# The last two batches' steps in one written order, and bias products over 128 rows

## The chip, the cores and the metric

One core of a Trainium2 chip runs the whole program. The metric is the device time of one execution in microseconds, lower is better. Engines are named as in the profile: PE is TensorE (PEld its weight loads), DVE is VectorE, ACT is ScalarE, POOL is GpSimd, SP is the queue that issues most DMAs.

## The reference

The function is a small vision tower on four images (batches), each cut into 256 patches of 320 values, with a class token ahead of them: 257 tokens of 256 features per batch. It has two layers. Layer 0 is an attention with 16 heads and a gated feed-forward part. Layer 1 is a linear attention and a mixture of experts. Every part works on a layer norm of the running sum and adds its result to it. The mixture is what the change is about:

```python
hs = einsum('bsd,ndf->nbsf', x, sw1) + sb1          # shared expert, every token
shared_out = einsum('nbsf,nfd->bsd', swiglu(hs), sw2) + sb2.sum(0)
probs = softmax(x @ gate_w + gate_b)                # 8 routed experts
topk_probs, topk_idx = top_k(probs, 2)
hr = einsum('bsd,edf->ebsf', x, rw1) + rb1          # routed experts
out_e = einsum('ebsf,efd->ebsd', swiglu(hr), rw2) + rb2
return shared_out + (out_e weighted by the chosen probabilities)
```

`swiglu` halves its argument and multiplies silu of the first half with the second. Everything is float32.

## The kernel before

Each engine has its own program, and all programs walk one list of steps, `walk()` (L196). The list comes from `timetable()` (L133), which gives every step a due time out of the table `AT` (L103); the steps are sorted by it. A step such as `("sa", 2)` means something on several engines: TensorE computes a product, ScalarE or VectorE takes it out of PSUM. Every engine meets the steps in the same order and runs its own instructions strictly in that order. Semaphores count finished steps, so a wait names the step that it waits for. PSUM is three double banks that rotate over the large steps and two single banks that rotate over the small ones (L209 to L212): a product waits until the step three (or two) earlier in its ring has been taken out.

The steps of the mixture, for batch b, are these.

- `ln 3`, `xm`, `gl`, `gate`: ScalarE normalises the batch (L1011), TensorE turns it to feature-major (L648) and ScalarE copies it to `XM` (L1028), TensorE multiplies with the gate weights (L836), ScalarE copies the 8 rows of logits (L1067), TensorE turns them back (L843); VectorE takes the maximum off and ScalarE the Exp (L1157).
- `cwT`: ten short VectorE instructions (L1540 to L1561) find the two chosen experts of each token, `mk`, and add them to a running count.
- `rk`, `eb`, `ls`: TensorE counts each token's place within its expert (L850 to L856); VectorE makes the indicator matrices `EB` and `RB` (L1574 to L1589; POOL makes `EB` for the first three batches), TensorE multiplies them to lists of token numbers and weights by slot (L865), and VectorE adds the list to `acc`. `eb` of a batch begins only when `ls` of the batch before is multiplied, since `RB` is one buffer.
- `sa`, `sb`, `sd`: the shared expert: two up products (L888), Silu on ScalarE into `es`, the gated product on VectorE (L1346), and the down product (L899 and L901) that VectorE adds to `X` (L1647), from where SP stores the batch to the output.
- `tot`, `pick`: after the last batch TensorE sums the counts, VectorE works out which expert owns each of 24 tiles of 128 slots (L1608 to L1632) and TensorE picks the token numbers of each tile (L873), which VectorE turns into row indices `idb`.

Then comes a loop over the 24 tiles. POOL fetches the 128 token rows of a tile by indirect DMA (L1283), three tiles ahead. TensorE turns them (L910), starts the up product with a bias product (L919: the tile's indicator `one` against the bias rows `bh`, 40 rows deep) and adds the weight products (L922), turns the gated result (L931), and does the same down (bias L939, weights L942). ScalarE does the Silu and scales the result by the slot's weight (`Y`, L1192), and POOL adds `Y` to the output or to a second sum by indirect DMA (L1304). At the end the second sum is added to the output. The bias of `sd` is also a product 40 rows deep (L899: ones against the shared bias).

Of the kernel before, what the change touches and what calls it, by code (L numbers as in the profile page):

```python
# [30 lines left out]
TC = 86  # L31
# [27 lines left out]
SLOTS = 128  # L59
# [73 lines left out]
def timetable():  # L133

    lag = AT["LAG"]
    for name, step in (
            ("s_tok0", ("tok", 0)), ("s_tokd0", ("tokd", 0)), ("s_rot", ("rot",)), ("s_split0", ("split", 0)),
# [9 lines left out]
        yield AT[name], step  # L147
    for i in range(2 * B):
        for n in range(12):
            yield 12 * i + n, ("p1", i, n)  # L150
            yield 12 * i + n + lag + 0.1, ("p2", i, n)
        yield 12 * i + AT["mT"], ("mT", i)
        if i >= 3:
            yield 12 * i - 25 + lag + 0.15, ("stk", i)
        for g in range(2):
            at = 12 * i + 6 * g + lag
            for t in range(NC):
                yield at + AT[f"pv{t}"], ("pv", i, g, t)
            yield at + AT["norm"], ("pvn", i, g)
            yield at + AT["norm"], ("osplit", i, g)  # L160
    for b in range(2, B):
        for name, step in (("ln0", ("ln", 0, b)), ("xt0", ("xt", 0, b)), ("q", ("q", b)), ("qs", ("qsplit", 2 * b)),
                           ("lat", ("lat", b)), ("k", ("k", b)), ("ks", ("qsplit", 2 * b + 1)), ("v", ("v", b))):
            yield 24 * (b - 1) + AT[name] - 0.05, step
    for b in range(B):
        at = 24 * b + lag + AT["wo"]
        yield at, ("wo", b)
        yield at, ("st", 1, b)
        at = AT["FFN_LAST"] if b == B - 1 else AT["FFN"] + b * AT["FFN_STEP"]
        for name, step in (("ln1", ("ln", 1, b)), ("xf", ("xf", b)), ("mix", ("mix", b)), ("mixl", ("mixl", b)),  # L170
                           ("r", ("r", b)), ("fk", ("fk", b)), ("fkl", ("fkl", b)), ("kv", ("kv", b)),
                           ("kv", ("st", 2, b))):
            yield at + AT[name], step
        at = AT["LAYER1"] + b * AT["LAYER1_STEP"]
        for name, step in (("ln2", ("ln", 2, b)), ("xt2", ("xt", 2, b)), ("q1", ("q1", b)), ("q1", ("k1", b)),
                           ("v1", ("v1", b)), ("v1", ("sq", b)), ("ke", ("ke", b)), ("ke", ("qe", b)),
                           ("kT", ("kT", b)), ("z", ("z", b)), ("kvm", ("kvm", b)), ("zn", ("zn", b)),
                           ("o", ("o", b)), ("o", ("o1split", b)), ("o1l", ("o1l", b)), ("wo1", ("wo1", b)),
                           ("wo1", ("st", 3, b)), ("ln3", ("ln", 3, b)), ("xm", ("xm", b)),
                           ("gl", ("gl", b)), ("gate", ("gate", b)), ("cwT", ("cwT", b)), ("rk", ("rk", b)),  # L180
                           ("eb", ("eb", b)), ("ls", ("ls", b))):
            yield at + AT[name], step
        at = AT[f"SH{b}"]
        yield at, ("sa", b)
        yield at + 0.1, ("sb", b)
        yield AT[f"SD{b}"], ("sd", b)
    yield AT["tot"], ("tot",)
    yield AT["pick"], ("pick",)
    yield AT["fill"], ("fill",)
    for p in range(2, 6):  # L190
        yield AT[f"W{p}"], ("split", p)
    for n in range(2):
        yield AT[f"L{n}"], ("load", n)


def walk():  # L196

    for _, step in sorted(timetable(), key=lambda entry: entry[0]):
        yield step


# [37 lines left out]
def tower(nc, xp, w_tok, rows, cls_rows, consts, weights, experts, biases, zeros, out):  # L239
# [33 lines left out]
    sb(g0, "room_n", [128, 2 * NC * D])  # L273
    xst = sb(g0, "xst", [128, 2, 2, SLOTS])
    hst = sb(g0, "hst", [128, 2, 2, SLOTS])
    one = sb(g0, "one", [40, 4, SLOTS], F32R)
    g0.close()
    sb(ctx, "room0", [128, size0])

# [120 lines left out]
    def home(e, a, n):  # L400
        return Wall[:, HOMES[e] + a:HOMES[e] + a + n]

    bh = sb(ctx, "bh", [40, N_BIAS], F32R)
    onr = sb(ctx, "onr", [40, TC], F32R)
    XM = sb(ctx, "XM", [128, B, 2, TP])
    es = sb(ctx, "es", [128, 2, 2, TP])
    glf = sb(ctx, "glf", [NE, TP])
# [19 lines left out]
    tQ = sb(ctx, "tQ", [TL, TILES])  # L427
    tc = sb(ctx, "tc", [TL, TILES])
    sel = sb(ctx, "sel", [KINDS, TILES])
    own = sb(ctx, "own", [40, TILES])  # L430
    tab = sb(ctx, "tab", [1, TILES], I32)
    cws = sb(ctx, "cws", [128, TILES])
    vac = sb(ctx, "vac", [128, TILES])
# [57 lines left out]
    def cc(name):  # L491
        a, n = C_COLS[name]
        return cst[:, a:a + n]
# [31 lines left out]
    def _(sp):  # L525
        def load_piece(p):
            if p >= 2:
                sp.wait_ge(w_lo, p - 1)
            n = piece(p)[0]
            if p < len(PIECES):  # L530
                a = W_COLS[PIECES[p][0]][0]
                sp.dma_start(stage[:, p % 2, 0:n], weights[:, a:a + n]).then_inc(s_stage[p % 2], 16)
            else:
                sp.dma_start(stage[0:40, p % 2, 0:n], biases).then_inc(s_stage[p % 2], 16)

        def store_qk(r):
            b, k = r // 2, r % 2
# [427 lines left out]
    def _(act):  # L965
# [9 lines left out]
        for step in walk():  # L975
            kind = step[0]
            if kind == "split":
# [8 lines left out]
                if p == 5:  # L986
                    act.wait_ge(v_free, FREE_NO["wo", B - 1] + 1)
                if p == len(PIECES):
                    act.activation(hi, stage[0:40, p % 2, 0:n], ACT.Copy).then_inc(w_hi, 1)
                else:  # L990
                    act.activation(hi, stage[:, p % 2, 0:n], ACT.Copy).then_inc(w_hi, 1)
            elif kind in ("tokd", "st"):
# [161 lines left out]
            elif kind == "gate":  # L1154
                b = step[1]
                act.wait_ge(v_free, FREE_NO[step] + 1)
                act.activation(ge[:, b % 2], glog[:, :, :], ACT.Exp).then_inc(ge_ok, 1)  # L1157
            elif kind == "sa":
                b = step[1]
                u = full(step)  # L1160
                if b >= 2:
                    act.wait_ge(v_full, V_NO["sd", b - 2] + 1)
                for m in range(2):
                    ins = act.activation(es[:, b % 2, m], u[:, m, 0:TP], ACT.Silu, bias=cc("b1")[:, m:m + 1])
                ins.then_inc(a_free, 1)
                if b == 1:
                    act.preload_act_table_set("natural_log_exp_and_others")

        def copy_rows(t):
# [143 lines left out]
    def _(dve):  # L1313
# [25 lines left out]
        def split(hi, lo, src, semaphore):  # L1339
            link(dve.tensor_copy(hi, src))  # L1340
            dve.tensor_tensor(lo, src, hi.bitcast(F32), ALU.subtract).then_inc(semaphore, 1)

        def hidden(n, u, bias, cols):

# [10 lines left out]
        for step in walk():  # L1355
# [207 lines left out]
            elif kind == "rk":  # L1563
                b = step[1]
                u = full(step)
                dve.wait_ge(run_ok, b + 1)
                counts = u[0:TC, 0, 0:NC * NE].rearrange("p (t e) -> p t e", e=NE).unsqueeze(1).broadcast_to([TC, 2, NC, NE])
                dve.tensor_tensor(pk2[:, :, :, :], which[:, :, :, :], counts, ALU.mult).then_inc(v_free, 1)
                dve.wait_ge(v_free, FREE_NO[step] + 1)
# [29 lines left out]
                    dve.tensor_tensor(acc[:, :, :], acc[:, :, :], found, ALU.add).then_inc(v_free, 1)  # L1599
            elif kind == "tot":  # L1600
                u = full(step)

                def rl(name):
                    a, n = R_COLS[name]
                    return row[:, a:a + n]

                w3 = tw[:, 0:NE * PLACES].rearrange("p (e j) -> p e j", j=PLACES)
                dve.tensor_tensor(w3, u[0:TL, 0, 0:NE].unsqueeze(2).broadcast_to([TL, NE, PLACES]),  # L1608
                                  rl("full").unsqueeze(1).broadcast_to([TL, NE, PLACES]), ALU.is_gt).then_inc(v_free, 1)
# [11 lines left out]
                link(dve.tensor_reduce(tQ[:, :], tF[:, :, :], AX, ALU.add))  # L1621
                link(dve.scalar_tensor_tensor(tc[:, :], tE[:, :], float(PLACES), rl("tile"), ALU.mult, ALU.add))
                link(dve.tensor_tensor(tc[:, :], tc[:, :], tQ[:, :], ALU.subtract))
                dve.tensor_scalar(own[:, :], tE[0:40, :], cc("expert")[0:40, :], None, ALU.is_equal)
                dve.tensor_scalar(sel[:, :], tc[0:KINDS, :], cc("kind")[0:KINDS, :], None, ALU.is_equal).then_inc(tab_ok, 1)
                link(dve.tensor_scalar(tQ[0:1, :], tE[0:1, :], NE - 1.0, None, ALU.min))
                b3 = [1, TILES, NE]
                link(dve.tensor_tensor(tF[0:1, :, :], tQ[0:1, :].unsqueeze(2).broadcast_to(b3),
# [20 lines left out]
        def expert_row(t):  # L1649

            if t >= 4:
                dve.wait_ge(down_done, t - 3)
            dve.tensor_scalar(one[:, t % 4, :], cc("ones")[0:40, :], own[:, t:t + 1], None, ALU.mult).then_inc(one_ok, 1)

        for n in range(2):
            dve.wait_ge(s_row3[n], 32)
# [19 lines left out]
def _layout(x, cls_tok, w):  # L1676
# [40 lines left out]
    for e in range(NE + 1):  # L1717
        experts[e, :, 0:4 * D] = halves(w1[e])
        experts[e, :, 4 * D:EXPERT] = halves(w2[e])
    biases = np.zeros((40, N_BIAS), f)  # L1720
    for at in (0, 32):
        biases[at:at + NE, 0:2 * D] = w["L1_ffn_rb1"]
        biases[at:at + NE, 2 * D:3 * D] = w["L1_ffn_rb2"]
# [61 lines left out]
```

## Time and profile before

| | us |
|---|---|
| median of 3 runs | 555.9 (554.54 to 557.53) |
| the profiled execution | 555.55 |
| its span, first to last instruction | 553.6 |
| PE busy | 449.4 (81% of the span) |
| DVE busy | 264.7 (48%) |
| ACT busy | 219.6 (40%) |
| POOL busy | 177.6 (32%) |

A row of a timeline gives the start in us from the span's start, the duration, the engine, the line, the operation, what is written and read with partitions and columns, and a count where like instructions were merged; the bracket says how long the engine stood idle before it and what ended that. A matmul's duration in a timeline includes its way through the array, so the distance between starts tells what one costs in a stream. A row of the chain of waits gives start, time on the chain, engine, tile and line. A row of a table of stretches gives the stretch, its length, and then the busy time and the instruction count of PE, PEld, DVE, ACT and POOL, the granted TensorE clock as a share of full speed, the DMA share and GB/s.

### The profile page before, as it was taken

What the parts mean: (1) busy time and instruction counts of PE and PEld (TensorE: products, weight loads), DVE (VectorE), ACT (ScalarE), POOL (GpSimd) and SP (SyncE); (2) the same over time, 40 slices, a digit from 0 to 9 for tenths busy, and PEclk for the clock granted to TensorE, in tenths of its full rate; (3) what the DMA queues carried; (4) which work ended last, traced back from release to release, by engine and by line L of the source; (5) the groups of instructions that cost most, each with busy time, mean ns of one, the idle gap of its engine ahead of it and who ended that gap; (6) DMA issues with size and microseconds to landing.
All of it is one profiled execution on the core that took longest, in us unless ns stands there. A gap on an engine that the chain in (4) does not pass through costs nothing.

```text
span 553.6 us, 7171 instructions
## 1 busy us (share of the span) xinstructions
PE 449.4 (81%) x2468; PEld 313.8 (57%) x2468; DVE 264.7 (48%) x638; ACT 219.6 (40%) x450; POOL 177.6 (32%) x266
## 2 busy tenths in 40 slices
PE   4376379779899798968659999979977899999980
PEld 3164256456555554837458997859655455555540
DVE  5723675735565557373654464675554222222210
ACT  0222225646345456467446846633300122222220
POOL 9822331213121621031224011232101246656551
PEclk9857678969657856877687999977987999999995
DMA  8328342332303130000040026000000223433435
GB/s 225 106 77 152 105 144 79 60 60 79 60 1 60 54 59 1 2 1 0 1 171 2 2 102 260 20 11 10 20 19 30 72 53 57 67 66 59 66 37 87
DMA packets 16888, 35.11 MB, mean 63 GB/s; under 512 B 2100, under 2 KB 12900, under 8 KB 16028
## 3 DMA queue, kind: packets, MB, share of 16 engines
q1 hardware_dynamic: 12038, 27.31, 18.1%
q0 software_dynamic: 4816, 7.35, 8.1%
q8 instruction: 20, 0.33, 0.2%
q14 instruction: 14, 0.11, 0.1%
HBM read 24.96 MB, written 11.86 MB: 67 GB/s over the span
## 4 chain that ended last, share of the span: by engine, by line
PE 27%; DVE 10%; issue 7%; POOL 7%; DMA 6%; ACT 4%; POOLq 0%; DVEq 0%; ACTq 0%
PE unit L621 4%; DMA second_sum<-Y,idb 3%; PE unit L622 3%; PE unit L623 3%; PE unit L888 3%; PE unit L901 3%; POOL xs L1283 2%; DMA tower_out<-Y,idb 2%; POOL second_sum L1304 2%; POOL tower_out L1304 2%; PE unit L922 1%; DVE st L1332 1%; DVE xm L1455 1%; PE unit L790 1%; PE unit L865 1%
## 5 line engine op out<-in xcount | busy, mean ns | idle before, releaser
L1412 DVE TENSOR_REDUCE mx<-unit 86x2 f32<-86x514 f32 x96 | 63.8, 686 | 36.9 <-PE unit L717 36.2
L1101 ACT ACTIVATE P<-unit 86x516 f32<-86x516 f32 x96 | 55.1, 588 | 31.0 <-PE unit L734 30.7
L717 PE MATMUL unit<-Kst,Qst 128*86 128x258 f32 x192 | 53.9, 381 | 12.3 <-DVE mx L1412 4.8
L734 PE MATMUL unit<-Qst,Kst 128*86 128x258 f32 x192 | 51.5, 362 | 11.8 <-DVE mx L1412 8.1
L717 PEld LDWEIGHTS unit<-Kst,Qst 128*86 128x86 f32 x192 | 30.4, 202 | 41.0 <-ACT P L1101 16.6
L922 PE MATMUL unit<-Wall,xst 128*128 x96 | 47.6, 618 | 0.0
L734 PEld LDWEIGHTS unit<-Qst,Kst 128*86 128x86 f32 x192 | 32.0, 201 | 22.6 <-DVE mx L1412 13.1
L744 PE MATMUL unit<-P,Vt 86*32 86x258 f32 (+1 forms) x384 | 42.2, 528 | 2.4 <-DVE of L1434 1.8
L1665 DVE TENSOR_TENSOR gsl<-unit,esl 128x256 f32<-128x256 f32 x24 | 10.2, 425 | 65.4 <-ACT esl L1186 65.4
L648 PE MATMUL unit<-cst,xn 86*128 86x86 f32 x96 | 12.4, 278 | 31.5 <-ACT xn L1011 27.7
L1255 POOL TENSOR_TENSOR dre<-den,rec 128x258 f32<-128x258 f32 x16 | 12.0, 750 | 80.5 <-ACT rec L1047 80.5
L1283 POOL DMA_INDIRECT xs<-token_rows,idb x24 | 23.8, 991 | 42.3 <-DVE idb L1637 27.5
L995 ACT ACTIVATE lnv<-mv,eps 86x3 f32<-86x3 f32 x20 | 5.9, 296 | 77.5 <-DVE mv L1335 77.5
L1224 POOL TENSOR_TENSOR nwt<-rst 86x3 f32<-86x3 f32 x20 | 4.4, 218 | 83.4 <-ACT rst L997 83.3
L648 PEld LDWEIGHTS unit<-cst,xn 86*128 86x128 f32 x96 | 10.1, 166 | 34.6 <-ACT xn L1011 24.3
L675 PE MATMUL unit<-wts,xps 112*86 112x256 f32 x72 | 21.4, 466 | 7.8 <-DMA xps<-patches 7.8
L942 PE MATMUL unit<-Wall,hst 128*128 x96 | 27.1, 405 | 0.0
L1186 ACT ACTIVATE esl<-unit 128x256 f32<-128x256 f32 x24 | 9.2, 384 | 44.0 <-PE unit L922 44.0
L1011 ACT ACTIVATE xn<-X,mrs,rstd 86x256 f32<-86x256 f32 x48 | 25.0, 593 | 3.5 <-POOL mrs L1235 3.5
L922 PEld LDWEIGHTS unit<-Wall,xst 128*128 128x128 f32 x96 | 16.3, 189 | 17.4 <-issue 17.4
L1304 POOL DMA_INDIRECT tower_out<-Y,idb x12 | 19.0, 1583 | 21.2 <-ACT Y L1192 17.1
L1259 POOL TENSOR_TENSOR ql<-qf,qh 128x516 fp32r<-128x516 f32 x8 | 10.3, 1283 | 43.6 <-ACT qh L1090 43.6
(266 smaller groups left out, 1082.8 us busy)
## 6 DMA issues: line engine op xcount, KB each, us to landing
Wall<-experts SPq DMA_DIRECT2D x9, 768.0 KB, 7.2
qk_scratch<-qh SPq DMA_DIRECT2D x8, 258.0 KB, 2.5
qk_scratch<-ql SPq DMA_DIRECT2D x8, 258.0 KB, 2.5
Qst<-qk_scratch SPq DMA_DIRECT2D x8, 258.0 KB
Kst<-qk_scratch SPq DMA_DIRECT2D x8, 258.0 KB
stage<-weights SPq DMA_DIRECT2D x3, 512.0 KB, 3.7
xps<-patches SPq DMA_DIRECT2D x4, 338.6 KB, 10.2
second_sum<-zeros SPq DMA_DIRECT2D x1, 1160.0 KB, 5.7
```

The lines of the kernel that those rows point to most:

```text
L621: pe.matmul(dst, lh, rh, start=first, stop=False)
L648: ins = pe.transpose(u[:, c, tok(t)], src[:, t, 128 * c:128 * c + 128], cc("ident")[0:TC, 0:TC])
L717: ins = pe.matmul(u[0:TC, j, 0:TP], Qst[i % 3][:, h, tok(n // 4)], Kst[i % 3][:, h, :], start=True, stop=True)
L734: ins = pe.matmul(u[0:TC, j, 0:TP], Kst[i % 3][:, h, tok(t)], Qst[i % 3][:, h, :], start=True, stop=True)
L744: ins = pe.matmul(u[32 * j:32 * j + 32, 0, 0:TP], Vt[b % 2][0:kn, t, 8 * (i % 2) + 4 * g + j, :], P[0:kn, g, 4 * t + j, :], start=t == 0, ...
L922: ins = pe.matmul(dst, xst[:, t % 2, c], Wall[:, 2 * D * c:][:, bass.ds(at, 2 * D)], start=False, stop=c == 1)
L942: ins = pe.matmul(dst, hst[:, t % 2, c], Wall[:, 4 * D + D * c:][:, bass.ds(at, D)], start=False, stop=c == 1)
L1011: ins = act.activation(xn[:, b % 2, t, :], X[:, b, t, :], ACT.Identity, bias=mrs[:, n, t:t + 1], scale=rstd[:, n, t:t + 1])
L1101: act.activation(P[:, g, k:k + 2, :], u[0:TC, :, 0:TP], ACT.Exp, scale=HD ** -0.5).then_inc(a_free, 1)
L1283: pool.indirect_dma_start(xs[:, t % 3], None, xrows, bass.IndirectOffsetOnAxis(ap=idb[:, t:t + 1], axis=0)).then_inc(s_xs[t % 3], 16)
L1304: pool.indirect_dma_start(second if t % 2 else out, bass.IndirectOffsetOnAxis(ap=idb[:, t:t + 1], axis=0), Y[:, t % 3], None, compute_op=A ...
L1412: dve.tensor_reduce(mx[:, i % 2, n // 4, a:a + 2], u[0:TC, :, 0:T], AX, ALU.max).then_inc(v_free, 1)
```

## The change

Three things change. First, 28 steps of the last batches get their place from a written list, `TAIL`, that overrides their due times; the rest of the walk keeps its order. Second, the step `tot` is cut in two: the part that works out offsets for TensorE's register (`tab`) becomes a step of its own after `ls` of batch 3. ScalarE's early load of the table for Exp moves from behind `sa` of batch 1 to behind `sa` of batch 0. Third, the bias products get 128 rows instead of 40: the bias array, `bh`, `onr`, `one` and `own` become 128 partitions tall, with zeros in the added rows, and the load of the biases grows from 160 KB to 512 KB.

```diff
+TAIL = [("cwT", 2), ("sa", 0), ("sb", 0), ("ls", 1), ("rk", 2), ("eb", 2), ("ln", 3, 3), ("xm", 3), ("gl", 3),
+        ("gate", 3), ("cwT", 3), ("sd", 0), ("rk", 3), ("eb", 3), ("ls", 2), ("sa", 1), ("sb", 1), ("tot",),
+        ("ls", 3), ("tab",), ("sa", 2), ("sb", 2), ("pick",), ("sd", 1), ("sa", 3), ("sb", 3), ("sd", 2), ("sd", 3)]
+PLACE = {step: 160.0 + 0.25 * n for n, step in enumerate(TAIL)}
...
-    for _, step in sorted(timetable(), key=lambda entry: entry[0]):
+    for _, step in sorted(timetable(), key=lambda entry: PLACE.get(entry[1], entry[0])):
...
-    one = sb(g0, "one", [40, 4, SLOTS], F32R)
+    one = sb(g0, "one", [128, 4, SLOTS], F32R)
...
-    bh = sb(ctx, "bh", [40, N_BIAS], F32R)
-    onr = sb(ctx, "onr", [40, TC], F32R)
+    bh = sb(ctx, "bh", [128, N_BIAS], F32R)
+    onr = sb(ctx, "onr", [128, TC], F32R)
...
-    own = sb(ctx, "own", [40, TILES])
+    own = sb(ctx, "own", [128, TILES])
...
-                sp.dma_start(stage[0:40, p % 2, 0:n], biases).then_inc(s_stage[p % 2], 16)
+                sp.dma_start(stage[:, p % 2, 0:n], biases).then_inc(s_stage[p % 2], 16)
...
-                if b == 1:
+                if b == 0:
                     act.preload_act_table_set("natural_log_exp_and_others")
...
+                if b == 0:
+                    link(dve.memset(own[:, :], 0.0))
...
                 dve.tensor_scalar(sel[:, :], tc[0:KINDS, :], cc("kind")[0:KINDS, :], None, ALU.is_equal).then_inc(tab_ok, 1)
+            elif kind == "tab":
+                dve.wait_ge(tab_ok, 1)
                 link(dve.tensor_scalar(tQ[0:1, :], tE[0:1, :], NE - 1.0, None, ALU.min))
...
-            dve.tensor_scalar(one[:, t % 4, :], cc("ones")[0:40, :], own[:, t:t + 1], None, ALU.mult).then_inc(one_ok, 1)
+            dve.tensor_scalar(one[:, t % 4, :], cc("ones"), own[:, t:t + 1], None, ALU.mult).then_inc(one_ok, 1)
...
-    biases = np.zeros((40, N_BIAS), f)
+    biases = np.zeros((128, N_BIAS), f)
```

From the step `gate` of batch 2 on, the order before was: sa 0, sb 0, ls 1, ln 3 3, cwT 2, xm 3, gl 3, sa 1, rk 2, sb 1, eb 2, gate 3, sa 2, sd 0, sb 2, ls 2, cwT 3, rk 3, eb 3, sa 3, sd 1, sb 3, tot, ls 3, pick, sd 2, sd 3.

## Rows read from the trace of the kernel before

**Rows 1.** Timeline of PE, waits in the last batches' steps
```profile
388.27 1.04 PE L836 MATMUL unit<-XM,cst 128*8 128x258 f32 x4 [0.69 <-ACT XM L1028]
...
407.55 0.33 PE L850 MATMUL unit<-mk,cst 86*86 86x24 f32 x2 [3.17 <-DVE mk L1553]
...
423.73 1.05 PE L873 MATMUL unit<-sel,acc 72*128 72x24 f32 x4 [3.19 <-DVE acc L1599]
```
**Rows 2.** Chain of waits from 397 to 427 us
```profile
397.42 0.28 PE unit L899
397.69 1.02 PE unit L901 x4
...
400.02 1.74 PE unit L888 x8
...
404.76 0.18 DVE gs L1540
...
408.64 3.29 PE unit L888 x8
...
418.66 0.15 DVE tw L1608
...
425.21 1.93 PE unit L901 x4
```
**Rows 3.** Table of stretches: around the short wait, behind the second long one
```profile
385.00:404.00 19.00, 18.31 (x114) 14.31 (x113) 9.80 (x33) 7.24 (x13) 2.62 (x2) 1.00 0.06 18
...
423.70:430.00 6.30, 6.27 (x17) 3.55 (x18) 0.52 (x3) 0.00 (x0) 3.10 (x3) 0.55 0.16 47
```
**Rows 4.** Timeline of PE, one tile of the expert loop
```profile
455.18 0.38 PE L910 MATMUL unit<-cst,xs 128*128 128x128 f32 x2
455.49 0.50 PE L919 MATMUL unit<-bh,one 40*128 40x512 f32 x1
455.93 1.99 PE L922 MATMUL unit<-Wall,xst 128*128 x4
457.75 0.38 PE L931 MATMUL unit<-cst,gsl 128*128 128x128 f32 x2
458.06 0.38 PE L939 MATMUL unit<-bh,one 40*128 40x256 f32 x1
458.37 1.13 PE L942 MATMUL unit<-Wall,hst 128*128 x4
459.33 0.38 PE L910 MATMUL unit<-cst,xs 128*128 128x128 f32 x2
```
**Rows 5.** Timelines of PE and PEld, loads ahead of and beside matmuls
```profile
350.91 0.28 PE L623 MATMUL unit<-Wqh,XTl 128*86 128x256 f32 x1
351.02 0.60 PE L790 MATMUL unit<-q1f,rbd 128*128 128x258 f32 x2
...
350.91 0.30 PEld L790 LDWEIGHTS unit<-q1f,rbd 128*128 128x128 f32 x2
...
393.88 0.20 PEld L843 LDWEIGHTS unit<-cst,glf 8*86 8x86 f32 x3 [0.34 <-issue]
...
397.62 0.66 PEld L901 LDWEIGHTS unit<-Wall,es 128*86 128x86 f32 x4
```
**Rows 6.** Timelines of ACT and DVE, steps of batch 3
```profile
383.18 1.28 ACT L1164 ACT_TABLE_LOAD   x1
385.21 1.58 ACT L1011 ACTIVATE xn<-X,mrs,rstd 86x256 f32<-86x256 f32 x3
...
411.22 0.95 DVE L1589 TENSOR_TENSOR RB<-at,row 86x768 f32<-86x768 f32 x1
```
**Rows 7.** Groups by line of POOL from 455.4 to 513.6 us
```profile
L1283 POOL DMA_INDIRECT xs<-token_rows,idb x14 | 13.8, 988 | 4.3 <-issue 4.3
L1304 POOL DMA_INDIRECT second_sum<-Y,idb x7 | 11.1, 1586 | 8.9 <-ACT Y L1192 6.4 <-DMA tower_out<-Y,idb 2.6
```
**Rows 8.** The page's DMA issues
```profile
stage<-weights SPq DMA_DIRECT2D x3, 512.0 KB, 3.7
```

More of the change, by code:

```diff
@@ L187, in timetable @@
     yield AT["tot"], ("tot",)
+    yield AT["tot"], ("tab",)
     yield AT["pick"], ("pick",)
@@ L988, in _ @@
                 if p == len(PIECES):
-                    act.activation(hi, stage[0:40, p % 2, 0:n], ACT.Copy).then_inc(w_hi, 1)
+                    act.activation(hi, stage[:, p % 2, 0:n], ACT.Copy).then_inc(w_hi, 1)
                 else:
@@ L1341, in split, with rl @@
             dve.tensor_tensor(lo, src, hi.bitcast(F32), ALU.subtract).then_inc(semaphore, 1)
+        def rl(name):
+            a, n = R_COLS[name]
+            return row[:, a:a + n]
         def hidden(n, u, bias, cols):
@@ L1601, in _ @@
                 u = full(step)
-                def rl(name):
-                    a, n = R_COLS[name]
-                    return row[:, a:a + n]
                 w3 = tw[:, 0:NE * PLACES].rearrange("p (e j) -> p e j", j=PLACES)
@@ L1623, in _ @@
                 link(dve.tensor_tensor(tc[:, :], tc[:, :], tQ[:, :], ALU.subtract))
-                dve.tensor_scalar(own[:, :], tE[0:40, :], cc("expert")[0:40, :], None, ALU.is_equal)
+                dve.tensor_scalar(own[0:40, :], tE[0:40, :], cc("expert")[0:40, :], None, ALU.is_equal)
                 dve.tensor_scalar(sel[:, :], tc[0:KINDS, :], cc("kind")[0:KINDS, :], None, ALU.is_equal).then_inc(tab_ok, 1)
+            elif kind == "tab":
+                dve.wait_ge(tab_ok, 1)
                 link(dve.tensor_scalar(tQ[0:1, :], tE[0:1, :], NE - 1.0, None, ALU.min))
```

## The prediction

> **What bounds the kernel now.** I read the busy table by stretches first, then the chain of waits from 376 us to the end, then the timelines of single engines in the two places that the change touches. Up to the gate product of batch 2 (380 us) the walk is as before, so only two stretches count: the last batches' steps, from 380 us to the loop's first turn at about 436, and the expert loop behind them. The drain behind the loop (the last scatters and the final addition) keeps its form.
>
> In the first stretch the chain runs over TensorE, with two long holes: it waits 3.17 us for the chosen experts of batch 3 and 3.19 us for the last list, and 0.69 us for the copy ahead of the gate logits [rows 1]. Behind each long hole the same products are dearer: eight L888 records take 1.74 us in one place and 3.29 right behind the hole, four L901 records 1.02 and 1.93 [rows 2]. The granted clock behind the second hole averages 0.55 of full speed, so most of that stretch ran at 1.2 GHz [rows 3]; around the 0.69 us wait it was 1.00 [rows 3].
>
> In the loop TensorE has no idle time, and one tile lasts from 455.18 to 459.33, 4.15 us [rows 4]. POOL has slack: its rows per tile are a fetch (0.99), a scatter (1.59) and 0.30 us between two DMAs, so 3.18 us with two such gaps (4.3 us over 14 fetches) [rows 7]. Whatever TensorE saves per tile, down to 3.18, comes off 24 times.
>
> **What a bias product costs, and what 128 rows change.** A bias product of 256 columns is followed by the next start after 0.28 us (L899) [rows 2]. A product of the same kind (float32 rounded, 256 columns) but 128 rows deep is followed after 0.11 us (L623 to L790) [rows 5], and there the next weights, 128 rows, are loaded from 350.91, while L623 still runs. Behind a bias product they are not: the load of L901 starts at 397.62, 0.27 us after the bias product's start, and its first product on the chain at 397.69, and PEld stands idle before the 8-row load of L843 in the same way [rows 5]. So what is lost stands at each change between a product of few rows and one of 128, on both sides. That it isn't the wait in front of the product: the row taken here is the second of the three bias products of an `sd`, which by the code waits for nothing, and it pays. That it isn't the change of number format: L623 to L790 is one, and hides its load.
>
> The price of a new bias product lies between 0.11 us (256 columns, 128 rows) and what is paid today (0.28 to 0.43). I take 0.12, and 0.24 for 512 columns, as the row of 128 rows is the same operation; the neighbours lose their exposed load too. Float32 products of 256 columns cost 1.74 / 8 = 0.2175 each in an undisturbed stream [rows 2].
>
> The Trainium skill (TensorE: Matmul & The Clock Gate, LDWEIGHTS (loading the stationary operand)) says that a weight load's time goes by its columns, and that 32 rows take as long as 128. By that alone the added rows would be worth nothing in the loop; this is the second rival below. The rows above show the load's duration in line with it, but its start moved.
>
> **The sum for the loop**, by tile, with today's starts [rows 4] and the unit prices above:
> - L919: 0.44 today (455.49 to 455.93), 0.24 after: 0.20
> - L939: 0.31 (458.06 to 458.37), 0.12: 0.19
> - L922: 1.82, 8 x 0.2175 = 1.74: 0.08
> - L942: 0.96, 4 x 0.2175 = 0.87: 0.09
> - L910 and L931, two turns of 128 columns each, 0.31 today, 2 x 0.11 = 0.22 after: 2 x 0.09 = 0.18
>
> That is 0.74 us, a tile of 3.41 us, still above POOL's 3.18, so TensorE stays the bound. 24 x 0.74 = 17.8 us. What is late next: POOL with 0.23 us to spare. A tile's rows are fetched behind the scatter of six tiles earlier; two tiles of TensorE time (6.8 us) stand against about 0.9 us to `Y` and POOL, 1.59 + 0.30 + 0.99, and the landing, so about 3 us are left for a landing. The ends for the loop: 0 (today's price) and 24 x 0.97 = 23 us (POOL's 3.18).
>
> **The sum for the last batches.** TensorE's waits and cold stretches go, and smaller ones come:
> - the 3.17 us wait for `mk` of batch 3 goes. The chain gate 3, `cwT` 3 now has `sd` 0 beside it. The chain from the gate product takes about 1 us for logits and Exp (an estimate) and 407.55 - 404.76 = 2.79 us for `cwT` [rows 1, 2]; `sd` 0 lasts 3 x (0.12 + 0.87) = 2.97. A wait of 0.8 is left: +2.4
> - the 3.19 us wait for `acc` goes: between `tot` and `pick` stand `ls` 3, `sa` 2 and `sb` 2, at least 2 x 1.74 us and the list product. VectorE needs 423.73 - 418.66 = 5.07 us for everything from `tot`'s first instruction to `pick`, and 1.4 us of that, `tab`, moves behind `acc`: +3.2
> - the eight L888 records behind the first hole at full clock: 3.29 - 1.74 = +1.55
> - two cold groups of L901 in `sd` 2: 2 x (1.93 - 1.02) = +1.8; `pick` itself at twice the clock, 1.05 to about 0.55: +0.5
> - 12 bias products of `sd`: 0.28 + 1.02 - 0.12 - 0.87 = 0.31 each: +3.7
>
> Against this:
> - ScalarE's table load (1.28 us) now stands between `sa` 0's Silu and the layer norm of batch 3, which starts 1.28 us later than at 385.21 and ends at 388.1 [rows 6]. Of that `rk` 2, moved ahead of `xm` 3, covers most: -0.4
> - `xm`, `gl` and `gate` of batch 3 now stand side by side. The 0.69 us wait of `gl` stays [rows 1]; `gate` has a like wait for the copy of its 8 rows, between 0 and 0.69, that `sa` 1 covered before: -0.45
>
> Sum: 2.4 + 3.2 + 1.55 + 1.8 + 0.5 + 3.7 - 0.85 = 12.3 us.
>
> The tightest new place is `ls` 3: `eb` 3 can begin only when `ls` 2 is multiplied, and takes from 408.64 (counts ready) to 412.17 today, 3.5 us [rows 2, 6]; `sa` 1 and `sb` 1, 2 x 1.74 = 3.48, and `tot` cover just that. If VectorE is late there by a microsecond, TensorE waits that microsecond, and `pick` follows.
>
> At nothing I cost: the clearing of `own` (one short VectorE instruction, where VectorE waits for TensorE's counts); `one` over 128 partitions (its 128 columns stay, and it is made a tile ahead, beside the up product before); the larger bias load. That one is issued at mid-kernel and first read some 96 us later; in SP's queue the stack loads of a later head group stand behind it, and the price is between 0 and the 3.7 us that a 512 KB load takes [rows 8], with several microseconds before those stacks are used. SP's stores and POOL's steps keep their order; stores of the first batches are issued earlier. `idb` is ready two `sd` and more before the loop, so the first fetches, waited for nowhere today, stay hidden.
>
> **Forecast.** The profiled execution took 555.55 us. 555.55 - 17.8 - 12.3 = 525.45; it lay 0.35 under the median of the runs, so 525.8.
>
> **Rivals.**
> - POOL paces the loop. If the scatter's wait for `Y` and for the scatter of two tiles earlier adds two more gaps of 0.30, a tile takes 3.78 and the loop gains 24 x 0.37 = 8.9: 555.55 - 12.3 - 8.9 + 0.35 = 534.7. For it: only 0.23 us apart, and a fetch's landing close behind. Against: back-to-back DMAs at 0.30 already include waits.
> - 128 rows bring nothing. The loop keeps 4.15 and `sd` its price; the longer `sd` 0 covers the 0.8 us wait: gain 12.3 - 3.7 + 0.8 = 9.4, 546.5. Against it: the loads of rows 5. This is what the rule of the Trainium skill cited above would make of the change.
> - The order only moves the holes: the chain over VectorE holds TensorE as long at `ls` 3 or `gate` 3 as at `rk` 3 and `pick` today, the clock falls there, and only `sd`'s 3.7 is gained: 555.55 - 3.7 - 17.8 + 0.35 = 534.4. For it: `ls` 3's cover is exact to 0.1 us; three waits within 4 us around `gate` 3 might cost the clock.
> - Slower: the loop's clock falls to 1.2 GHz, because TensorE then waits for POOL in each tile. A tile of 3.41 would take 6.8, 24 x 2.67 = 64 us more: 555.9 - 12.3 + 64 = 608. It decides only if the waits come near the 3 us after which the clock fell; waits of 0.69 left it.
>
> **How the numbers follow.** Forecast 68%, POOL 15%, no gain from rows 9%, moved holes 6%, slower 2%. The forecast's own range is 520 to 531. From 519 (loop at POOL's pace, 24 x 0.97 = 23 us instead of 17.8) to 536 both middle rivals are in and about 2 in 10 are out. A measurement of this kernel can tell about 0.5% (2.8 us); all cases but the last are faster by more: 0.96, same 0.02, slower 0.02.
>
> **What would show it.** Right: L922 to L922 in the loop 3.4 us apart, PEld loads of L922 and L901 starting before the bias product is over, POOL's wait for `Y` shrunk to some 0.2 us a tile; no wait of 3 us on PE between 380 us and the loop, granted clock 1.0 there; the loop's first turn at about 423 us. Wrong: loads behind L919 still at its end (second rival), TensorE idle in each tile ahead of L910 (first), a wait ahead of `ls` 3 with a cold stretch behind it (third).

## The result and the profile after

The median after is 532.2 us (528.4 to 539.0), of before on the same chip 555.2 (554.1 to 557.5); the ratio is 0.955, 95% interval 0.951 to 0.960. The execution that was profiled took 532.12 us with a span of 529.6, against 555.55 and 553.6 before. The forecast of 525.8 was 6.4 us too low: 532.2 lies above the 520 to 531 that the prediction called its own range, and inside its wider 519 to 536. Executions more than 1.5% above the fastest of the same kernel are slow ones and are left out of ratios and of the times that are compared below: 539.0 of after, two with rows alone (539.5 and 540.9), one with 72 rows (531.4).

Most lines of TensorE, ScalarE and POOL are numbered 7 higher in after: L926 is L919 of before. Three marks cut the span of both kernels: the turn of batch 2's gate logits (where the new order begins), the loop's first turn, and TensorE's last product.

| stretch, us | before | after | gained | forecast |
|---|---|---|---|---|
| start to gate turn of batch 2 | 379.69 | 381.86 | -2.2 | 0 |
| from there to the loop's first turn | 56.06 | 45.10 | 11.0 | 12.3 |
| loop, first turn to last product | 100.12 | 84.10 | 16.0 | 17.8, with the drain |
| drain, to the end of the span | 17.73 | 18.54 | -0.8 | 0 |

The steady loop came out near the forecast. The timelines of PE and of PEld in the kernel after (start, duration, line, tile, shape):

```profile
451.26 0.38 PE L917 MATMUL unit<-cst,xs 128*128 128x128 f32 x2
451.40 0.48 PE L926 MATMUL unit<-bh,one 128*128 128x512 f32 x1
451.72 1.88 PE L929 MATMUL unit<-Wall,xst 128*128 x4
453.44 0.38 PE L938 MATMUL unit<-cst,gsl 128*128 128x128 f32 x2
453.57 0.36 PE L946 MATMUL unit<-bh,one 128*128 128x256 f32 x1
453.77 1.03 PE L949 MATMUL unit<-Wall,hst 128*128 x4
454.64 0.38 PE L917 MATMUL unit<-cst,xs 128*128 128x128 f32 x2
```
```profile
451.37 0.19 PEld L926 LDWEIGHTS unit<-bh,one 128*128 128x128 f32 x1
451.48 0.43 PEld L929 LDWEIGHTS unit<-Wall,xst 128*128 128x128 f32 x2
```

A tile takes 3.38 us (451.26 to 454.64) where it took 4.15 [rows 4]. The bias product L926 is followed after 0.32 us and L946 after 0.20 (0.44 and 0.31 before); L929 takes 1.72, L949 0.87, the two turns 0.14 and 0.13. The two PEld rows show why: the first weights of L929 begin to load at 451.48, 0.08 us behind the start of the bias product, which still streams. PEld in a tile of before, whose bias product started at 440.27:

```profile
440.27 0.18 PEld L919 LDWEIGHTS unit<-bh,one 40*128 40x128 f32 x1 [0.17 <-issue]
440.69 0.30 PEld L922 LDWEIGHTS unit<-Wall,xst 128*128 128x128 f32 x2 [0.24 <-issue]
```

There the load of the bias rows begins only with its own product, and the load behind it 0.42 us later.

But some turns wait for their rows. PE at the late turns, and POOL at the first scatter, in the kernel after:

```profile
433.36 0.44 PE L917 MATMUL unit<-cst,xs 128*128 128x128 f32 x2 [0.78 <-DMA xs<-token_rows,idb]
444.46 0.44 PE L917 MATMUL unit<-cst,xs 128*128 128x128 f32 x2 [0.77 <-DMA xs<-token_rows,idb]
468.58 0.44 PE L917 MATMUL unit<-cst,xs 128*128 128x128 f32 x2 [0.29 <-DMA xs<-token_rows,idb]
489.60 0.44 PE L917 MATMUL unit<-cst,xs 128*128 128x128 f32 x2 [0.56 <-DMA xs<-token_rows,idb]
```
```profile
439.70 1.63 POOL L1311 DMA_INDIRECT tower_out<-Y,idb  x1 [8.06 <-DMA tower_out<-X]
441.63 1.00 POOL L1290 DMA_INDIRECT xs<-token_rows,idb  x1 [0.30 <-issue]
```

The brackets name what ended the idle time. POOL's first scatter adds into the output and so waits for the store of batch 3 to the same rows; the fetch of 441.63, whose rows TensorE lacks at 444.46, stands behind that scatter in POOL's program.

In the last batches the two waits of over 3 us are gone. What came in their place, PE in the kernel after:

```profile
390.44 0.66 PE L655 MATMUL unit<-cst,xn 86*128 86x86 f32 x6 [1.12 <-ACT xn L1018]
391.79 1.89 PE L843 MATMUL unit<-XM,cst 128*8 128x258 f32 x4 [0.69 <-ACT XM L1035]
394.14 0.39 PE L850 MATMUL unit<-cst,glf 8*86 8x8 f32 x3 [0.47 <-ACT glf L1074]
394.46 0.52 PE L906 MATMUL unit<-bh,onr 128*86 128x256 f32 x1
394.77 1.91 PE L908 MATMUL unit<-Wall,es 128*86 128x256 f32 x4
...
399.36 0.27 PE L857 MATMUL unit<-mk,cst 86*86 86x24 f32 x2
```

And the table of stretches (length, busy time and instructions of PE, PEld, DVE, ACT and POOL, granted clock, DMA share, GB/s):

```profile
390.00:394.00 4.00, 2.55 (x10) 0.87 (x10) 1.95 (x8) 1.27 (x3) 2.62 (x2) 0.69 0.09 24
394.00:398.00 4.00, 3.86 (x13) 2.74 (x14) 2.82 (x11) 1.59 (x3) 0.00 (x0) 0.50 0.15 47
398.00:404.00 6.00, 6.00 (x49) 5.48 (x48) 2.42 (x12) 0.00 (x0) 0.00 (x0) 0.97 0.05 15
404.00:427.00 23.00, 21.73 (x120) 17.95 (x118) 13.17 (x39) 2.52 (x6) 3.13 (x3) 1.00 0.13 39
```

Three short waits stand in a row, 1.12, 0.69 and 0.47 us, with little work between them. In this stretch the granted clock falls: L843 takes 1.89 us behind the first two waits, where the same product took 1.04 before [rows 1], and from 394 to 398 the clock is 0.50, which is 1.2 GHz, though TensorE hardly idles there. `sd` 0 runs in it: 4.90 us from L906 to the next step (394.46 to 399.36).

### The profile page after: what moved, and what is told of

It is laid out like the page before. It is cut to its first block, busy times and chain, and to the rows that moved or that the text cites. A ratio compares the mean times of both kernels' runs of the same rounds, so it can differ in the third digit from the quotient of the medians.

```text
span 529.6 us, 7173 instructions
## 1 busy us (share of the span) xinstructions
PE 425.7 (80%) x2468; PEld 311.0 (59%) x2468; DVE 265.1 (50%) x639; ACT 219.9 (42%) x450; POOL 177.3 (33%) x266
## 4 chain that ended last, share of the span: by engine, by line
PE 33%; DVE 10%; DMA 6%; ACT 5%; issue 4%; POOL 1%; POOLq 0%; DVEq 0%; ACTq 0%
PE unit L929 5%; PE unit L628 4%; PE unit L630 4%; PE unit L629 4%; PE unit L949 2%; PE unit L908 2%; DMA tower_out<-X 2%; DMA xs<-token_rows,idb 2%; DVE st L1339 2%; DMA second_sum<-Y,idb 1%; PE unit L895 1%; ACT xn L1018 1%; DVE xm L1466 1%; PE unit L872 1%; PE unit L797 1%
## 5 line engine op out<-in xcount | busy, mean ns | idle before, releaser
L724 PE MATMUL unit<-Kst,Qst 128*86 128x258 f32 x192 | 55.4, 390 | 14.7 <-DVE mx L1423 5.3
L929 PE MATMUL unit<-Wall,xst 128*128 x96 | 45.1, 592 | 0.0
L655 PEld LDWEIGHTS unit<-cst,xn 86*128 86x128 f32 x96 | 10.8, 176 | 35.4 <-ACT xn L1018 24.9
L929 PEld LDWEIGHTS unit<-Wall,xst 128*128 128x128 f32 x96 | 18.3, 191 | 12.5 <-issue 11.5
L682 PE MATMUL unit<-wts,xps 112*86 112x256 f32 x72 | 19.9, 441 | 6.8 <-DMA xps<-patches 6.8
L949 PE MATMUL unit<-Wall,hst 128*128 x96 | 24.7, 380 | 0.0
```

Of the source, the lines that this page charges most:

```text
L655: ins = pe.transpose(u[:, c, tok(t)], src[:, t, 128 * c:128 * c + 128], cc("ident")[0:TC, 0:TC])
L724: ins = pe.matmul(u[0:TC, j, 0:TP], Qst[i % 3][:, h, tok(n // 4)], Kst[i % 3][:, h, :], start=True, stop=True)
L929: ins = pe.matmul(dst, xst[:, t % 2, c], Wall[:, 2 * D * c:][:, bass.ds(at, 2 * D)], start=False, stop=c == 1)
L949: ins = pe.matmul(dst, hst[:, t % 2, c], Wall[:, 4 * D + D * c:][:, bass.ds(at, D)], start=False, stop=c == 1)
```

## The experiments

**Each half alone.** The first keeps the order of before and makes only the bias rows 128 deep (the diff, against before); the second is after with the same tiles 40 deep again.

```diff
-    one = sb(g0, "one", [40, 4, SLOTS], F32R)
+    one = sb(g0, "one", [128, 4, SLOTS], F32R)
...
-    bh = sb(ctx, "bh", [40, N_BIAS], F32R)
-    onr = sb(ctx, "onr", [40, TC], F32R)
+    bh = sb(ctx, "bh", [128, N_BIAS], F32R)
+    onr = sb(ctx, "onr", [128, TC], F32R)
```

> The kernel before with only the bias products 128 rows deep, in the old order of the last batches. Theory (a product of few rows makes the loads on both its sides wait): a tile of the loop falls from 4.15 to about 3.38 us as in the changed kernel, the sd groups from 1.30 to 0.98, the holes of 3.2 us stay: 24 x 0.77 = 18.5 minus what POOL gives back, plus about 3.7: 555.2 - 20 = 535. Rival (the loop's gain in the changed kernel came from the new order, by a clock or a DMA that falls differently): the tile stays near 4.15, 551 or more. Prefix: if the first step that the change touches (gate of batch 2) again starts 2 us later than before, the 512 KB load is to blame; if it scatters, nothing is.

> The changed kernel with bias products 40 rows deep again, so the new order alone. Theory: the tile goes back to 4.15 us, the last batches keep most of their gain; from gate of batch 2 to the loop's first turn 56.1 us before, 45.1 with both parts, about 48 here: 555.2 - 8 = 547. Rival (order does nothing by itself, the holes move): above 551.

Before measured 557.7 us on that chip. Rows alone: 530.5 and 534.1 us. Order alone: 550.3 us, ratio 0.988 (0.981 to 0.995). From gate turn to first turn, rows alone take 52.78 us and order alone 48.55, against 56.06: they gain 3.28 and 7.51, in sum 10.8 of the 11.0 that both together gain. With rows alone the two long holes stay; PE there:

```profile
405.03 0.33 PE L850 MATMUL unit<-mk,cst 86*86 86x24 f32 x2 [3.17 <-DVE mk L1553]
420.31 1.05 PE L873 MATMUL unit<-sel,acc 72*128 72x24 f32 x4 [3.19 <-DVE acc L1601]
```

So the order takes the holes away and the rows shorten the products, each by itself. In whole times rows alone stand as far below before as after does, so what the order adds to the rows is read from the profiled executions: from the gate turn to the end of the span before takes 173.9 us, rows alone 154.0, order alone 171.5, both 147.7. In the loop and the drain order alone lost 5.1 us (122.96 against 117.85): its first two tiles ran at the lower level. PE in the kernel with order alone, and the stretch around it:

```profile
430.02 3.78 PE L929 MATMUL unit<-Wall,xst 128*128 x4
434.88 3.78 PE L929 MATMUL unit<-Wall,xst 128*128 x4
439.87 1.98 PE L929 MATMUL unit<-Wall,xst 128*128 x4
```
```profile
431.00:439.00 8.00, 8.00 (x14) 3.37 (x13) 0.61 (x2) 1.07 (x3) 0.95 (x1) 0.50 0.20 68
```

TensorE had waited 1.04 us for `X` and 1.25 us behind it just before; with 128 rows the second of these is 0.42 us and the clock stayed at 1.00. But before, with 40 rows, waits nearly as long at the same place and kept its clock; its PE, and two stretches of 1 us around it:

```profile
437.35 0.43 PE L910 MATMUL unit<-cst,xs 128*128 128x128 f32 x2 [1.17 <-issue]
```
```profile
436.00:437.00 1.00, 0.19 (x2) 0.00 (x0) 0.09 (x1) 0.38 (x1) 0.54 (x1) 1.00 0.13 35
438.00:439.00 1.00, 1.00 (x3) 0.49 (x3) 0.00 (x0) 0.21 (x1) 0.94 (x1) 1.00 0.59 146
```

So what decides that the clock falls at this place stays open, and so does why the second wait is longer with 40 rows.

**How many rows.** After with 64 and with 72 rows in place of 128.

```diff
-    bh = sb(ctx, "bh", [128, N_BIAS], F32R)
-    onr = sb(ctx, "onr", [128, TC], F32R)
+    bh = sb(ctx, "bh", [64, N_BIAS], F32R)
+    onr = sb(ctx, "onr", [64, TC], F32R)
```

> The changed kernel with bias products 64 rows deep. Theory A (the array is used in a different height up to 64 rows, and a change of height is what exposes the loads): like 40 rows, a tile of 4.15 us, time about 547 as e2. Theory B (cost grows with the missing rows): a tile near 3.9. Theory C (any size that is a full multiple of 32 hides): a tile of 3.38, time as the changed kernel, 530 to 533.

> The changed kernel with bias products 72 rows deep. Theory A (a height above 64 rows is the same use of the array as 128): a tile of 3.38 us, time as the changed kernel, 528 to 533. Theory B (cost grows with the missing rows): a tile near 3.8, 541. Theory C (only multiples of 32 hide): 4.15, 547.

64 rows: 550.5 us (549.7 to 551.4), and a tile takes 4.16 us. 72 rows: 523.6 us, and a tile takes 3.37. PE and PEld, first the kernel with 64 rows:

```profile
490.32 0.50 PE L926 MATMUL unit<-bh,one 64*128 64x512 f32 x1
490.76 1.98 PE L929 MATMUL unit<-Wall,xst 128*128 x4
492.58 0.38 PE L938 MATMUL unit<-cst,gsl 128*128 128x128 f32 x2
```
```profile
490.75 0.30 PEld L929 LDWEIGHTS unit<-Wall,xst 128*128 128x128 f32 x2 [0.25 <-issue]
```

and the kernel with 72:

```profile
488.47 0.48 PE L926 MATMUL unit<-bh,one 72*128 72x512 f32 x1
488.78 1.88 PE L929 MATMUL unit<-Wall,xst 128*128 x4
490.50 0.38 PE L938 MATMUL unit<-cst,gsl 128*128 128x128 f32 x2
```
```profile
488.55 0.42 PEld L929 LDWEIGHTS unit<-Wall,xst 128*128 128x128 f32 x2
```

The bias product is followed after 0.44 us at 64 rows, as at 40, and after 0.31 at 72, as at 128; the products behind it take 1.82 against 1.72, and their first load begins 0.43 us behind the start of the bias product against 0.07. It is not the missing rows that cost, nor a number that isn't a multiple of 32 (64 is one, 72 is not): somewhere from 64 to 72 rows a step is taken. The Trainium skill (TensorEngine Tiling (Array Packing), Tiling Modes) lists an array of 128 rows, of 64 and of 32, and says under Key Properties that a change of the mode, not of the tile alone, drains TensorE. The step between 64 and 72 rows agrees: up to 64 the bias products would run in another mode than their neighbours, and each would be a change there and one back. What the profile itself shows is the load that begins late; the drain as such has no row.

**The store.** After, with each batch's store to the output cut in two.

```diff
-                sp.dma_start(out[TP * b:TP * b + TP].rearrange("(t p) d -> p t d", p=TC), X[:, b]).then_inc(s_base[b], 16)
+                dst = out[TP * b:TP * b + TP].rearrange("(t p) d -> p t d", p=TC)
+                sp.dma_start(dst[0:80], X[0:80, b]).then_inc(s_base[b], 16)
+                sp.dma_start(dst[80:TC], X[80:TC, b]).then_inc(s_base[b], 16)
...
-        pool.wait_ge(s_base[0], 16)
+        pool.wait_ge(s_base[0], 32)
```

> After, with the base store of every batch cut in two: its first 80 partitions and its last 6, in two transfers; the waits on it count both. After's store of batch 3 (86 partitions x 3 KB, issued at 426.93) landed 11.82 us later at a DMA share of .13 to .14, and POOL's first scatter waited 8.06 us for it; the fetches queued behind that scatter then came to TensorE .78 and .77 us late. Theory S (the count of 86 partitions keeps the store on a few of the 16 DMA engines, and this is what the loop's first fetch waits come from): both pieces have landed under 5 us after issue, the first scatter waits under 1.5 us, the waits of .78 and .77 are gone (about 1.5 us less from the first turn to the end of the span: 102.64 to 101.1), the later ones of .29 and .56 stay. Rival T (the landing time is set by the bytes a row or by what else runs, not by the count): the store still lands after 10 us or more, the wait of 8 us and the fetch waits stay, no change. Rival U (the store is faster, but the fetch waits come from the fetches' own landing of 2.8 to 4.6 us): the 8 us are gone and the fetch waits stay near 2.4 us in sum.

526.8 us, ratio 0.951 (0.947 to 0.956). This interval overlaps that of after (0.951 to 0.960), which was measured at another time, so the gain is read from the profiled executions. First turn to the end: 101.05 us against 102.64. SP's own waits for the last store in the kernel after:

```profile
SPq L608 <- DMA tower_out<-X: 11.6, 1, 11.6
```

and with the store cut, the same view, a stretch behind a store that was issued at 412.86, and POOL's first scatter:

```profile
SPq L610 <- DMA tower_out<-X: 1.8, 1, 1.8
```
```profile
413.00:416.00 3.00, 3.00 (x17) 2.49 (x15) 0.63 (x2) 0.84 (x2) 1.24 (x2) 1.00 0.65 191
```
```profile
432.68 1.63 POOL L1313 DMA_INDIRECT tower_out<-Y,idb  x1 [5.74 <-ACT Y L1201]
```

The wait falls from 11.6 to 1.8 us. Not all of the 11.6 is this one store: after issues the store of batch 2 at 423.99 and that of batch 3 at 426.93, and the first fetches move in the same time. A stretch of after in which nothing but a transfer from 86 partitions moves is the one from 394 to 398 us, shown above (the normalised rows of batch 3, issued at 390.41): 47 GB/s at 0.15 of the DMA engines' time, about 2 of 16. With the store cut, and fetches beside it, it is 191 GB/s at 0.65. This is the rule that the Trainium skill gives (DMA: Bandwidth & Descriptors, Why a DMA increments its semaphore by 16 and not by 1): a transfer is spread over the largest number up to 16 that divides the slowest dimension of both sides, which for 86 is 2. Which engines a transfer ran on no row here shows, but the shares agree. Both waits of 0.8 us on TensorE are gone; three of 0.4 us are left. One number of my expectation was wrong: POOL still waits 5.74 us at the first scatter, since `Y` of the first tile isn't there earlier (10.43 us behind the first turn). So of after's 8.06 us the store made only 2.3. Fetches beside the slow store landed later: eight of them in the stretch from 400 to 445 us had a median landing of 5.5 us, ten with the store cut 2.8.

**Six buffers.** After, with the rows of a tile fetched six tiles ahead.

```diff
+    xs2 = sb(g0, "xs2", [128, 3, D])
...
-        for t in range(3):
+        for t in range(6):
             fetch(t)
...
-            if n + 3 < TILES:
-                fetch(n + 3)
+            if n + 6 < TILES:
+                fetch(n + 6)
```

> After with six buffers for the fetched rows in place of three, so that POOL issues the fetch of a tile six tiles ahead, and three more fetches ahead of the first scatter; the base store is left as it is. Theory S' (the loop's fetch waits on TensorE, 2.4 us in four places, are late fetches and nothing else): all four are gone though POOL's wait of 8 us for the store stays; first turn to the end of the span 100.2 us and not 102.6. Rival V (POOL is late by the store's 8 us and the scatters, not the fetches, set the end): the waits go from TensorE, but the end of the span lies as late as before, with Y's three buffers full and ScalarE's copies into Y waiting for scatters: 102 to 103 us. Rival W (a queue with more fetches in it lands each of them later): landings over 5 us and waits of the same sum.

527.2 us, ratio 0.952 (0.946 to 0.959), which overlaps after's interval too. No wait for fetched rows is left on TensorE. The loop takes 81.01 us on TensorE (424.57 to 505.58), 3.1 less than after's 84.10, where 2.4 us of waits were seen (a turn that waits 0.77 us comes 0.94 us late and the next one 0.06 more); first turn to the end 99.53 against 102.64. POOL's first scatter is no earlier than in after (13.5 us behind the first turn, 12.7 there), and costs nothing now.

**A second order.** After, with the shared expert's products of batch 1 moved between the three short waits, and ScalarE's table load back behind `sa` 1.

```diff
-TAIL = [("cwT", 2), ("sa", 0), ("sb", 0), ("ls", 1), ("rk", 2), ("eb", 2), ("ln", 3, 3), ("xm", 3), ("gl", 3),
-        ("gate", 3), ("cwT", 3), ("sd", 0), ("rk", 3), ("eb", 3), ("ls", 2), ("sa", 1), ("sb", 1), ("tot",),
-        ("ls", 3), ("tab",), ("sa", 2), ("sb", 2), ("pick",), ("sd", 1), ("sa", 3), ("sb", 3), ("sd", 2), ("sd", 3)]
+TAIL = [("cwT", 2), ("sa", 0), ("sb", 0), ("ls", 1), ("rk", 2), ("eb", 2), ("ln", 3, 3), ("xm", 3), ("sa", 1), ("gl", 3),
+        ("sb", 1), ("gate", 3), ("cwT", 3), ("ls", 2), ("sd", 0), ("rk", 3), ("eb", 3), ("sa", 2), ("sb", 2), ("tot",), ("sd", 1),
+        ("ls", 3), ("tab",), ("sa", 3), ("pick",), ("sb", 3), ("sd", 2), ("sd", 3)]
...
-                if b == 0:
+                if b == 1:
                     act.preload_act_table_set("natural_log_exp_and_others")
```

> After with one more change of the last two batches' order: the shared expert's products of batch 1 stand between ln-turn, gate product and gate turn of batch 3 (sa 1 ahead of gl 3, sb 1 ahead of gate 3), ls 2 ahead of sd 0, the others move up, pick stands behind sa 3. In after, TensorE waits 1.12, .69 and .47 us in a row there, then the granted clock is .69 and .50 from 390 to 398 while sd 0 runs, and its groups take 3.4 us longer than later ones in sum with the loads. Theory F (these waits are what the clock falls behind, and work put in their place is paid in full): the waits fall to under .5 us in sum, the clock stays at 1.0 through sd 0, and from the gate of batch 2 to the first turn of the loop it takes 41 to 42 us and not 45.1. Rival G (the holes only move: filled here, they open where the moved products stood, at rk 3, ls 3 or pick): new waits of 1.5 us or more there, 44 to 46 us in sum. Rival H (sd 0 is slow whatever stands ahead of it, for its weights are loaded for the first time): its groups stay at .21 and 1.7 us at a clock of 1.0.

523.6 us, ratio 0.944 (0.940 to 0.948). Gate turn to first turn takes 39.63 us and not 45.10. The table of stretches and PE of this kernel:

```profile
390.00:394.00 4.00, 4.00 (x31) 2.87 (x29) 3.49 (x13) 1.93 (x5) 1.25 (x1) 1.00 0.10 26
394.00:398.00 4.00, 4.00 (x28) 3.41 (x28) 1.49 (x6) 1.93 (x4) 1.38 (x2) 1.00 0.13 43
```
```profile
398.83 0.36 PE L906 MATMUL unit<-bh,onr 128*86 128x256 f32 x1
399.03 1.02 PE L908 MATMUL unit<-Wall,es 128*86 128x256 f32 x4
...
401.85 0.26 PE L857 MATMUL unit<-mk,cst 86*86 86x24 f32 x2
```

PE is busy in every microsecond of the two stretches, the clock is 1.00, and `sd` 0 takes 3.02 us (398.83 to 401.85) where it took 4.90. That rules out that `sd` 0 is slow by itself. The other way round, each of the five other kernels that keep the three waits (order alone, 64 and 72 rows, the store, six buffers) shows a stretch of 4 us at 0.50 behind them, while rows alone waits 0.65 and 0.69 us there and stays at 1.00. No wait is left on TensorE from the gate turn to the loop but the 1.04 us ahead of the first turn, so the holes did not move elsewhere in these steps. In the loop of this kernel two turns wait 2.2 us for their rows. The gain of 5.5 us is more than the 4 expected: the four waits, 2.5 us in sum, 1.9 of `sd` 0, 0.85 of L843 (1.89 to 1.04 us), and 0.2 not itemised.

**All three.** The second order, the store cut and six buffers.

> After with all three: the store cut in two, the second order, six buffers. If theories S, F and S' hold, their gains add where they don't overlap (the store's and the buffers' gain is the same 1.5 us): about 3.5 us in the last batches and 2.4 us in the loop, near 526 us beside after's 532 on the same chip. If G or V hold, 529 to 533.

520.8 us (520.0 to 524.3), ratio 0.942 (0.937 to 0.947): its interval lies below that of after. Last batches 39.64 us, first turn to end 99.57: the gain of the order and that of the buffers add, and the store's is contained in the buffers'. All that TensorE still waits for from 378 us on:

```profile
PE unit L924 <- DVE X L1664: 1.0, 1, 1.0
PE unit L924 <- issue: 0.4, 1, 0.4
```

## Why the forecast was right in direction and 6.7 us short

The profiled execution was forecast at 525.45 us and took 532.12. By the steps:

- **128 rows in the loop: right in sum.** The tile was forecast at 3.41 us and is 3.38. Inside it the two bias products came out dearer (0.32 and 0.20 us against 0.24 and 0.12), and the two turns cheaper by as much (0.14 and 0.13 against 0.22 each). Rival two, rows that bring nothing, is refuted by the run with rows alone. The Trainium skill's rule behind it (TensorE: Matmul & The Clock Gate, LDWEIGHTS (loading the stationary operand)), that a load's time doesn't go by its rows, agrees with the trace (0.18 us for the 40-row load of L919, 0.19 for the 128-row load of L926); but what changed was when the load can begin. The kernels with 64 and 72 rows set the ground right: I argued by 40 rows against 128, and the step lies between 64 and 72.
- **The loop at 17.8 us: the size of one term missed.** TensorE alone would have gained 19.1 (100.12 to 81.01, as the run with six buffers shows); 0.75 of that is the wait ahead of the second turn, 1.17 before and 0.42 after, which the sum did not hold. Late rows took 3.1 back and the drain 0.8: the last scatter started 4.1 us behind TensorE's last product and not 3.2. The step that failed is "the first fetches, waited for nowhere today, stay hidden", together with the count that three microseconds are left for a landing. It left out the store of batch 3, which I had priced at nothing because SP keeps its order. Before, SP waited 10.5 us for it too, and it was over ahead of the first scatter at 448.44; with the faster first tile it wasn't, by 2.3 us. The store is half of it: cutting it brought back 1.6 of the 3.1 us, and three late turns stayed that only the deeper fetch took away.
- **POOL as the pace (rival one): no.** POOL's wait for `Y` shrank to 0.2 us a tile over the 0.30 between two DMAs, as forecast (0.30 us ahead of a fetch, 0.49 ahead of a scatter, once POOL had caught up), and a steady tile stayed at 3.38 us.
- **The last batches at 12.3 us: 11.0, in two terms.** Rows: 3.28 against 3.7. Order: 7.51 against 8.6. The holes at `mk` and `acc` went as said. The wait of 0.8 us that was to stay at `rk` 3 never came, as `sd` 0 ran so long that it covered it; the `pick` has none; `ls` 3, called the tightest place, waits 0.23. What failed is the step on the clock: "around the 0.69 us wait it was 1.00" was carried to three waits in a row. I had named that danger in the third rival and priced it at a chance of 6%, all or nothing, instead of putting a part of it in the sum. It cost 1.9 us at `sd` 0 and 0.85 at L843 (in the runs with 64 rows, the cut store and six buffers L843 took 1.11 to 1.19 and `sd` 0 5.7 or more), and the wait for the layer norm was 1.12 us where 0.4 was allowed for. These come to 3.7 with the 0.23; the rest of the order's gain was larger than forecast, in part because the first sixteen products behind the gate turn took 3.75 us and not 4.50, since the clock was still low there in the run of before (0.78 from 379.7 to 384). So that 11.0 came near 12.3 is in part luck: terms of the order missed by 3.7 us one way and by about 2.6 the other.
- **The first turn at 423 us: 427.** 2.2 us of that is the part ahead of the change. The rows show no sign of the larger bias load: with 40 rows the gate turn starts at 379.7 (before) and 378.7 (order alone), with 128 at 378.1 (rows alone), 381.9 (after), and 376.9 to 383.4 in the four kernels made from after with the same program up to there. This part is the spread of single executions, and it is as large as some of the gains above.
- **The slower case: it did not come about in the kernel after**, but order alone shows it in small: two tiles at 1.2 GHz.

## What to carry to other kernels

A product of few rows between products of 128 costs on both sides, so look at when the load behind it begins, not how long the load takes, and pad it past the step (72 rows were enough here). When waits are taken away, sum the ones that come in their place: three short waits with little work between them (2.3 us) cost about as much again in clock (2.75 us), and filling them paid twice. And when a loop becomes faster, ask which transfers were hidden only by its slowness: the last store ahead of it, and the depth of its fetches.

## What the runs showed of the hardware that I had not expected

- Products of 40 and 64 rows cost alike, of 72 and 128 alike: followed after 0.44 and after 0.31 to 0.32 us at 512 columns.
- A transfer from 86 partitions moved at 47 GB/s with 0.15 of the DMA engines' time. The last store, from 86 partitions too, was waited for over 11.6 us; cut into 80 and 6 partitions, 1.8 us. Fetches beside it landed after 5.5 us and not 2.8.
- Waits of 1.12, 0.69 and 0.47 us within 5 us went with a granted clock of 0.69 and then 0.50, while around a single wait of 0.69 us it was 1.00 [rows 1, 3], as it was around 1.04 and 1.17 us ahead of the loop of before.
